# Base expert ahead of the ranking, its weights split on ScalarE and VectorE, three quarters of the last statistics inside the attention

### What is the reference?

```python
def _L1_ffn_ref(x, gate_w, base_gate_up, base_down, expert_gate_up, expert_down):
    H, I, E, TOP_K = (256, 704, 8, 2)
    def _silu_mul_mlp(x, w_gate_up, w_down):
        gu = x @ w_gate_up
        g, u = jnp.split(gu, 2, axis=-1)
        return jax.nn.silu(g) * u @ w_down
    xt = x.reshape(-1, Hd)
    base_y = _silu_mul_mlp(xt, base_gate_up, base_down)
    logits = xt @ gate_w.T
    rw = jax.nn.softmax(logits.astype(jnp.float32), axis=-1)
    top_w, top_e = jax.lax.top_k(rw, TOP_K)
    top_w = top_w / top_w.sum(axis=-1, keepdims=True)
    ...
    return (moe_y + base_y).reshape(B, S, Hd)

# in the caller, behind the attention
h = _layernorm(x, axis=-1) * (1 + cb) + sb
x = x + gb * _L1_ffn_ref(h, ...)
```

### Which lines change?

GpSimd no longer splits the base expert's weights. ScalarE makes the high part of gate and up inside the last normalisation, VectorE its low part and the gated down weights between the second and third chunk of `xrow`; the parts of the down weights follow ahead of the ranking. TensorE begins the base expert as soon as the router is done. The ranking's eight steps are put between the units of the first front, two at a time; the count follows behind that front; the steps of `dispatch` are put between the units from the second chunk on, four at a time. The statistics of the first three chunks are taken in the attention's last head, behind each chunk's output.

```diff
@@ SyncE, experts @@
-                sp.wait_ge(m_raw[1], 2)
+                sp.wait_ge(b_lo, 1)
                 for k in range(KB):
                     load_gu(first, k)
-                sp.wait_ge(m_raw[1], 5)
+                sp.wait_ge(b_lo, 3)
                 load_dn(first)
@@ GpSimd, experts @@
-                split(1, 0, raw_gu, (egu_hi[0], egu_lo[0]), raw_dn, (edn_hi[0], edn_lo[0]),
-                      [(e_gu[0], 16), (e_gu[1], 16), (e_dn, 32)])
@@ VectorE, norm @@
+                    if n == 3 and c == 1:
+                        base_weights()
                     if c >= 2:
                         turned(c - 2)
...
+            def base_weights():
+
+                dve.wait_ge(b_hi, 1)
+                dve.tensor_tensor(egu_lo[0][:, :, :], raw_gu[:, :, :], egu_hi[0][:, :, :].bitcast(F32), ALU.subtract).then_inc(b_lo, 1)
+                dve.wait_ge(e_const, 9)
+                dve.wait_ge(e_dn, 32)
+                dve.tensor_tensor(raw_dn[:, :, :], raw_dn[:, :, :], gates[1][:, 1:2, :].to_broadcast(list(raw_dn.shape)),
+                                  ALU.mult).then_inc(b_lo, 1)
@@ VectorE, ranks: a yield behind each of its eight steps @@
                 done(dve.tensor_reduce(top[:, :], sc[:, :, :], AX.X, ALU.max))
+                yield
...
@@ VectorE, experts @@
-                ranks(1, in_turn(m_top[1], 2))
-                dve.tensor_scalar(chosen[:, :, :], rank[:, :, :], 2.0, None, ALU.is_lt).then_inc(e_mask, 1)
+                dve.wait_ge(b_hi, 2)
+                dve.tensor_tensor(edn_lo[0][:, :, :], raw_dn[:, :, :], edn_hi[0][:, :, :].bitcast(F32), ALU.subtract).then_inc(b_lo, 1)
+                ranked = ranks(1, in_turn(m_top[1], 2))
...
-                at = work.next()
-                dve.wait_ge(work_full, at + 1)
-                dve.tensor_copy(place[:, :, :].rearrange("p t e -> p (t e)"), bank[at % WORK][:, 0:(NT + 1) * E]).then_inc(work_free, 1)
-                dve.wait_ge(work_free, at + 1)
...
-                        for _ in range(4):
-                            next(routed, None)
+                        for _ in range(4 if c else 2):
+                            next(routed if c else ranked, None)
                     base_lo(c * FT + FT - 1)
+                    if c == 0:
+                        for _ in ranked:
+                            pass
+                        dve.tensor_scalar(chosen[:, :, :], rank[:, :, :], 2.0, None, ALU.is_lt).then_inc(e_mask, 1)
+                        at = work.next()
+                        dve.wait_ge(work_full, at + 1)
+                        dve.tensor_copy(place[:, :, :].rearrange("p t e -> p (t e)"), bank[at % WORK][:, 0:(NT + 1) * E]).then_inc(work_free, 1)
+                        dve.wait_ge(work_free, at + 1)
@@ VectorE, softmax_attention, outputs @@
+                    if j == H1 - 1 and q < NC_ - 1:
+                        dve.wait_ge(x_done[2], added.at() + 1)
+                        dve.wait_ge(s_free, work_s.at() + S_RING)
+                        statistics(3, range(q * TC, (q + 1) * TC))
...
-                norm(3)
+                norm(3, NT - TC)
@@ ScalarE, norm @@
                 act.activation(rstd[:, :], vsum[:, :], ACT.Sqrt, scale=1.0 / D, bias=eps_ln[:, :]).then_inc(n_std[n], 1)
+                if n == 3:
+                    for k in range(KB):
+                        act.wait_ge(e_gu[k], 16)
+                    act.activation(egu_hi[0][:, :, :], raw_gu[:, :, :], ACT.Copy).then_inc(b_hi, 1)
@@ ScalarE, experts @@
-                act.wait_ge(m_top[1], 10)
-                act.activation(sc[:, :, :], sc[:, :, :], ACT.Exp).then_inc(m_exp[1], 1)
+                act.wait_ge(b_lo, 2)
+                act.activation(edn_hi[0][:, :, :], raw_dn[:, :, :], ACT.Copy).then_inc(b_hi, 1)
...
                     base_hi(c * FT + FT - 1, freed)
+                    if c == 0:
+                        work.next()
+                        act.wait_ge(m_top[1], 10)
+                        act.activation(sc[:, :, :], sc[:, :, :], ACT.Exp).then_inc(m_exp[1], 1)
@@ TensorE, experts @@
-                counted()
-                pe.wait_ge(m_raw[1], 2)
+                pe.wait_ge(b_lo, 1)
                 for c in range(NC_):
...
                     if c == 0:
-                        pe.wait_ge(m_raw[1], 5)
+                        counted()
+                        pe.wait_ge(b_lo, 3)
                         pe.wait_ge(m_top[1], 3)
```

More of the change, by code:

```diff
@@ L351, in two_blocks @@
         e_glo = sem("e_glo")
+        b_hi = sem("b_hi")
+        b_lo = sem("b_lo")
         e_dhi = sem("e_dhi")
@@ L1123, in mixture @@
                 done = in_turn(m_top[n], 2)
-                ranks(n, done)
+                for _ in ranks(n, done):
+                    pass
                 for _ in shares(n, done):
@@ L1624, in next_hi @@
                     act.activation(egu_hi[half][:, k, :], raw_gu[:, k, :], ACT.Copy).then_inc(e_ghi, 1)
-                work.next()
                 for c in range(NC_):
```

### What does the profiler show before the change?

How to read it: one execution, slowest core, us unless ns; L and a number is a source line. 1 busy time by engine, 2 the same in 40 slices (tenths; PEclk the granted TensorE clock), 3 DMA queues, 4 the chain that set the end, 5 groups by cost and what they waited for, 6 DMA issues and landing times.

```text
span 2528.2 us, 38317 instructions
## 1 busy us (share of the span) xinstructions
PE 2293.6 (91%) x14192; PEld 2004.3 (79%) x14192; DVE 1701.4 (67%) x3984; ACT 1224.1 (48%) x2321; POOL 417.6 (17%) x301
## 2 busy tenths in 40 slices
PE   4999969969999999999999999999999859999991
PEld 4898848858888788788788788888787738999991
DVE  5434466777767767777777777777777764677772
ACT  4111133245555555555555555555555523677760
POOL 3000022220000000000010010010000035555545
PEclk8677769979999999999999999999999969999996
DMA  6000000010000000000000000000000002466653
GB/s 205 1 0 0 0 15 15 10 34 1 1 1 18 1 10 8 1 18 1 1 18 1 1 18 1 1 18 1 1 1 1 15 20 95 147 214 211 200 173 108
DMA packets 71647, 100.12 MB, mean 40 GB/s; under 512 B 6224, under 2 KB 62288, under 8 KB 71504
## 3 DMA queue, kind: packets, MB, share of 16 engines
q1 hardware_dynamic: 68432, 89.79, 11.2%
q0 software_dynamic: 3072, 8.43, 1.0%
HBM read 79.77 MB, written 18.43 MB: 39 GB/s over the span
## 4 chain that ended last, share of the span: by engine, by line
PE 79%; DVE 15%; ACT 2%; issue 1%; POOL 1%; DMA 1%; SPq 1%; DVEq 0%; POOLq 0%; ACTq 0%
PE bank L1806 66%; PE bank L2190 6%; DVE x L1437 4%; PE bank L1930 3%; DVE pT_lo L1408 3%; DVE zT_lo L1415 1%; POOL part L857 1%; PE bank L1911 1%; PE bank L1937 1%; DVE prob L1388 1%; DVE xrow L974 1%; DVE QT_lo L1362 1%; DVE stats L935 1%; ACT QT_hi L1711 1%; SPq L552 1%
## 5 line engine op out<-in xcount | busy, mean ns | idle before, releaser
L1759 ACT ACTIVATE pT_hi<-bank 128x512 fp32r<-128x512 f32 (+3 forms) x640 | 326.7, 533 | 410.9 <-PE bank L2190 410.7
L1408 DVE TENSOR_TENSOR pT_lo<-bank,pT_hi 128x512 fp32r<-128x512 f32 (+3 forms) x640 | 378.4, 608 | 117.2 <-ACT pT_hi L1759 102.3
L1731 ACT ACTIVATE prob<-prob,nmax 128x1024 f32<-128x1024 f32 (+7 forms) x384 | 343.1, 895 | 77.9 <-DVE nmax L1396 77.7
L1388 DVE TENSOR_SCALAR_CACHE_REDUCE prob<-bank 128x512 f32<-128x512 f32 (+2 forms) x576 | 322.6, 595 | 1.4 <-PE bank L1806 1.3
L2190 PE MATMUL bank<-ident,prob 128*128 128x128 f32 x2176 | 320.6, 272 | 0.0
L2190 PEld LDWEIGHTS bank<-ident,prob 128*128 128x128 f32 x2176 | 264.9, 140 | 54.6
L1806 PE MATMUL bank<-pT_hi,V_hi 128*128 128x512 f32 (+3 forms) x640 | 261.3, 408 | 33.6 <-DVE pT_lo L1408 33.4
L1806 PE MATMUL bank<-KT_hi,QT_hi 128*128 128x512 f32 (+3 forms) x640 | 261.5, 409 | 26.8 <-DVE prob L1388 24.9
L1806 PE MATMUL bank<-KT_hi,QT_lo 128*128 128x512 f32 (+3 forms) x640 | 235.2, 367 | 0.0
L1806 PE MATMUL bank<-pT_hi,V_lo 128*128 128x512 f32 (+3 forms) x640 | 234.4, 366 | 0.0
L1806 PE MATMUL bank<-KT_lo,QT_hi 128*128 128x512 f32 (+3 forms) x640 | 234.4, 366 | 0.0
(11 more groups left out here) (328 smaller groups left out, 5478.6 us busy)
## 6 DMA issues: line engine op xcount, KB each, us to landing
raw_gu<-in_gu_dram SPq DMA_DIRECT2D x48, 704.0 KB, 4.7
raw_dn<-in_down_dram SPq DMA_DIRECT2D x24, 640.0 KB, 4.2
rows<-blank SPq DMA_DIRECT2D x1, 5934.0 KB, 29.1
xg<-rows SPq DMA_DIRECT2D x23, 258.0 KB, 5.0
answers<-ys SPq DMA_DIRECT2D x23, 256.0 KB, 4.8
wmod<-in_wmod_dram SPq DMA_DIRECT2D x2, 1536.0 KB, 9.2
x<-in_x_dram SPq DMA_DIRECT2D x4, 512.0 KB, 8.9
wkq<-in_w_k_dram SPq DMA_DIRECT2D x16, 128.0 KB, 2.3
```

Source lines behind the costliest of these rows:

```text
L1388: ins = dve.tensor_scalar(p[:, at0 + c * CH:at0 + c * CH + n], b[:, 0:n], 1.0, LOWEST, ALU.mult, ALU.max, accum_out=p[:, at0 + width + c:a ...
L1408: dve.tensor_tensor(pT_lo[:, s, r0:CH], bank[S_RING + s][:, r0:CH], pT_hi[:, s, r0:CH].bitcast(F32), ALU.subtract).then_inc(s_plo, 1)
L1731: return act.activation(p, p, ACT.Exp, bias=nmax[:, q, r:r + 1], accum_out=rsum[:, half, q, r:r + 1])
L1759: act.activation(pT_hi[:, s, r0:CH], bank[S_RING + s][:, r0:CH], ACT.Copy).then_inc(s_phi, 1)
```

### How fast was the old version?

| what | value |
|---|---|
| time, median of 3 runs | 2527.39 us (2523.11 to 2529.4) |
| profiled execution, its time | 2530.37 us |
| profiled execution, its span | 2528.2 us |
| TensorE (PE) busy | 2293.6 us, 91% |
| VectorE (DVE) busy | 1701.4 us, 67% |
| ScalarE (ACT) busy | 1224.1 us, 48% |
| GpSimd (POOL) busy | 417.6 us, 17% |

### What happened to the run time?

The edit hardly moved the run time (+0.37%).

The changed kernel took 2531.57 us (median of 20 runs, 2518.55 to 2546.79), the kernel before 2521.01 us (20 runs, 2511.61 to 2530.58) on the same chip. The ratio is 1.0037, with a 95% interval of 1.0019 to 1.0054: slower, by 0.2 to 0.5%. A second comparison on another chip gave 1.0004 (0.9970 to 1.0039), so the loss is small; the two intervals overlap between 1.0019 and 1.0039. The spread of the runs goes with the clock granted to TensorE: over the 20 runs of the changed kernel its mean is 0.939 of full speed in the shortest and 0.931 in the longest.

The account below looks back on a forecast made before the run. TensorE was taken as the bound, 91% busy except between attention and base expert. Of 31 us, 6.5 to 9.5 remain, less about 2 for restarting and up to 2 for statistics: 2522.5 us, 8 in 10 between 2515 and 2529.

Parts of the forecast that it names:

- GpSimd's split held up VectorE: Normalisation ahead of the base expert: twelve VectorE xrow passes take 18.67 us during the split; all sixteen need about 5.5 without GpSimd.
- the base expert would begin about 31 us earlier: After the attention: normalisation 16 us earlier, ranking (7.5 us) and count (7.4 us) moved behind, base expert beginning near 2044.5.
- a wait of some 14 us for the first routed rows: Turn of the first rows: TensorE gets there near 2143, the rows land near 2156 to 2159.5.
- The restart of TensorE at the lower clock: Behind the wait for the first rows: TensorE restarting at half clock costs about 2 us.
- first term: Attention: twelve statistics passes placed within it, 0.33 us each, cost up to 2 us.
- Second term: Up to the turn of the first rows: of the 31 us gained, only 6.5 to 9.5 us remain.
- The weight copy that starts the scatter: Start of the row scatter: before at 2105.83, it falls at about 2106 to 2109 in the changed kernel.
- The count: Behind the base expert's first front and the 4 us wait for the interleaved ranking: takes 4 to 7 us.
- The way to the slower side: First units: ranking holds up VectorE, scatter some 12 us later, about 2531 us; slower by over 0.3%: chance 0.12.

### Why was the prediction wrong?

**The main cause of the outcome.** The change shortens the normalisation as meant, but it puts the start of the dispatch one chunk later, and the dispatch feeds the scatter of the token rows, which takes 47 us until the first rows are loaded again. So TensorE, which used to find the rows ready, waits 14.5 us for them ahead of the last chunk, and the whole gain of an earlier base expert shrinks to 3.4 us. Against that stands the part of the statistics that went into the attention: it costs 5.5 to 7.1 us in the last head and saves at most 0.5 us behind it (base expert 26.8 us behind the attention's end with them there, 26.9 without). With only the dispatch made denser (eight steps instead of four between the units, nothing else) the wait disappeared and the kernel took 2514.41 us against 2528.03 of the kernel before; with only the split of the weights kept, it took 2506.36 us against 2524.64. Beginning the base expert ahead of the ranking was worth little even then: with the denser dispatch the rows were turned 130.1 us behind the attention's end, and 132.4 us with ranking and count ahead of the base expert. Of the 31 us by which its products begin earlier, about 15 are ranking and count moved behind them, and the count's 7.4 us are work of TensorE that must still be done; only the wait for the ranking became shorter (4.2 us instead of 7.7).

**What was right.** The forecast was that GpSimd's split held up VectorE, that without it the base expert would begin about 31 us earlier, and that most of this would be lost in a wait of some 14 us for the first routed rows. From the attention's end the base expert begins after 26.8 us instead of 57.5, which is 30.7 earlier, and the wait is 14.5 us in one trace of the changed kernel and 15.0 in another. That the size of the wait fits so well is partly luck: TensorE came to the turn of the rows 129.9 us behind the attention's end, forecast 124.9, and the rows were ready at 144.4, forecast 138 to 141.5, so both came some 3 to 6 us late. The restart of TensorE at the lower clock behind it was put at about 2 us; the stretch from the turn of the rows to the end grew by 2.3 and 1.6 us in the two traces, and by 0.2 where the wait was removed.

**The step that failed, first term: "twelve statistics passes within the attention (0.33 us each) up to 2".** It put 4 us of passes at no more than 2, without saying why half of them would be hidden. The three groups of four stand behind the outputs of the last head, where VectorE's next pieces are what TensorE waits for. The intervals there grew from 48.4 to 55.5 us: 4.2 of the 7.1 are the passes themselves, in full, and the rest is TensorE at a mean clock of 0.92 and 0.69 where it had been full. With the statistics put back behind the attention the intervals were 48.4 us again. In two other kernels that keep the statistics the clock dropped only in the last of these intervals, and their sum grew by 5.5 us. Over the whole attention the four traces with the statistics in it took 1507.2 to 1507.3 us and the two with them put back 1500.0 and 1499.8, so 7.2 to 7.5 less; the one trace of the kernel before took 1502.5, at a lower clock in two earlier stretches. This term alone was too small by 3 to 5.5 us.

**Second term: "Only 6.5 to 9.5 us remain of the 31".** What remains is what the rebuilt stage gains before the rows are turned. It was 3.4 in one trace of the changed kernel and 2.8 in the other. The weight copy that starts the scatter was put at 88 to 91 us behind the attention's end and came at 94.2. (Its terms add up to 89 to 92, with the 30.2 us that lay between the base expert's beginning and the copy in the kernel before.) The count, reckoned at 4 to 7 us, took 7.4, and the 222 products behind it began at the lower clock and took 38.80 us, 2.6 more than the 36.23 at the full one: TensorE had waited 4.2 us for the ranking just ahead of the count, and the clock granted in the count was 0.50. The reckoning had room for the lower clock in the count, but none for it in the first chunk's back behind the count. The copy is on the chain that ends last, so each microsecond of this went straight into the end. With the statistics put back behind the attention the clock happened to be full before the count was over: there the copy came at 89.8 us and 7.4 us remained, both as forecast.

Together the two terms turn a forecast of 4.9 us faster into 3.6 us slower by stages, taken against the one trace of the kernel before; against an attention of 1500 us, as in the two kernels with the statistics put back, it would be some 6. The times say 4.8 to 13.6 us slower in one comparison (ratio 1.0019 to 1.0054) and between 7.6 faster and 9.8 slower in the other (0.9970 to 1.0039 of 2524.64). What the first comparison shows beyond the stages (its medians are 10.6 us apart) stays open. The length of the linear attention, whose code is the same, went from 320.9 to 337.5 us over seven traces of the six kernels, and with it the granted clock: from 75 us on it took 245.9 us at a mean of 0.75 and 262.5 at 0.70. Such a spread may shift a comparison of twenty runs, but no trace of a run above 2531 us is there to show it.

**The start of the reckoning** was also off: the median of three runs of the kernel before (2527.39 us) lies above its median over 20 (2521.01). That brought the forecast nearer to the outcome by chance: taken from 2521.01, the same gain of 4.9 us gives 2516.1.

**The way to the slower side was seen but wrongly placed.** It was to come from the ranking between the first units holding up VectorE by another 12 us, to about 2531; on a chain that ends last 12 us more make 2534.5, so that the measured 2531.57 lies near the written figure is no support for it. The ranking behaved as reckoned (the count began 20.1 us after the base expert, against 20); the loss came from the statistics and the clock, ahead of and behind it.

### What carries over to other kernels?

When work is brought forward by moving a small step behind it, ask what that step feeds: here the ranking and the dispatch are a few microseconds of VectorE, but a 47 us scatter hangs on them, and its start counts, not that of the large products. A group of small passes put "where the engine has room" costs its full length if the next piece of that engine is what TensorE waits for, and in these traces the clock fell on top (0.92 and 0.69 in the last head). And one at a time is worth the trouble: of three edits in this change one was worth 15 us, one cost some 5 to 7.5, and one lost most of what was left until a single number in it was changed, and gained 2.3 us then.

### What did the runs show of the hardware?

VectorE was held by GpSimd for the whole of an instruction, not merely slowed. In the timeline of the kernel before, in the normalisation (start, us, engine, what):

```profile
2030.03 6.24 POOL L759 TENSOR_TENSOR egu_lo<-raw_gu,egu_hi 128x2816 fp32r<-128x2816 f32 x1
```

```profile
2030.23 6.20 DVE L974 TENSOR_SCALAR xrow<-x,msum,rstd 128x256 f32<-128x256 f32 x1
```

One pass, whose median in that normalisation is 0.40 us, lasts 6.20 us and ends 0.16 us behind GpSimd's instruction (2036.43 against 2036.27). The 16-element pass ahead of it took 4.77 us beside a GpSimd instruction of 4.88, and 0.17 in the changed kernel, where GpSimd splits no weights. The Trainium skill, "GPSIMD Engine Reference", Specifications, says that GpSimd shares its interfaces to SBUF with VectorE, with contention for some forms of VectorE's instructions; the trace agrees that there is contention, and its measure here is the length of the other engine's instruction.

The linear attention, the same code in every kernel, took between 320.9 and 337.5 us to its end in seven traces, and its length follows the granted clock. From 75 us on it took 245.94 us at a mean granted clock of 0.75 in the shortest (a trace of the changed kernel) and 262.49 at 0.70 in the longest (the kernel with the denser dispatch). The other five lie between, in the same order by length and by clock. The later stages repeat to within 3 us wherever their code is the same and no wait of TensorE precedes them. The Trainium skill, "TensorE: Matmul & The Clock Gate", "What's actually happening", says that the same kernel can have a different number of products at the low clock from run to run; the traces agree, with mean clocks of 0.71 and 0.75 in two traces of the changed kernel itself, and 10.3 us between them in the length of this code. The count behind the ranking is one line on which the clock differed: its 32 products took 6.63 us in two traces of the changed kernel and in that with the denser dispatch, and 4.67 in that with the statistics put back, with the same wait ahead of them (4.2 us in all four).
